# Logits inside the first normalisation, shared products inside the routing chain, the bias product in fp32r, and centring on ScalarE

## The diff under test

The first norm gets its own function, `normalise_and_score`. In it ScalarE centres the tiles, as `rstd * x - mean * rstd`, with the shift made by a small VectorE operation. The router's weights are split into a high and a low part, side by side in 32 columns, and TensorE multiplies them with `XH` and `XL` of each finished block between the transposes of later tiles; the last block's product is made in two pieces at the end. In routing, `up(0)` to `up(2)` run at the start and `up(3)` behind the first gates; `hidden` and `low_part` of the first two steps stand among the picks. The gates are split into high and low, stacked in 96 rows with `b3` split likewise, and multiplied in fp32r. The order of the remaining `up` and `down` is written out.

```diff
-            def centre(m):
-                dve.wait_ge(rstd_ready, m + 1)
-                nc.vector.tensor_scalar(g.X[:, m, :], source(m), mv[:, m, 0:1], rstd[:, m:m + 1], ALU.subtract,
-                                        ALU.mult).then_inc(x_ready, 1)
+            def shift(m):
+                dve.wait_ge(rstd_ready, m + 1)
+                nc.vector.scalar_tensor_tensor(out=moved[:, m:m + 1], in0=mv[:, m, 0:1], scalar=-1.0, in1=rstd[:, m:m + 1],
+                                               op0=ALU.mult, op1=ALU.mult).then_inc(shift_ready, 1)
...
+            for t in range(TILES + LAG + 1):
+                if t < TILES:
+                    stats_of(t)
+                if 1 <= t <= TILES:
+                    inverse_std(t - 1)
+                if t < TILES:
+                    variance(t)
+                if 1 <= t <= TILES:
+                    shift(t - 1)
+                if t > LAG:
+                    low_part(t - LAG - 1)
...
+            def centre(m):
+                act.wait_ge(shift_ready, m + 1)
+                nc.scalar.activation(g.X[:, m, :], pr[m % RING][:], ACT.Identity, bias=moved[:, m:m + 1],
+                                     scale=rstd[:, m:m + 1]).then_inc(x_ready, 1)
...
             act.wait_ge(eps_ready, 1)
             for t in range(TILES + LAG):
...
                 if t < TILES:
+                    deviation(t)
+                if t >= LAG:
+                    high_part(t - LAG)
+                if 1 <= t <= TILES:
+                    centre(t - 1)
+                if t >= 2 * PER_BLOCK and t % PER_BLOCK == 1:
+                    copy_scores(t // PER_BLOCK - 2)
+            copy_scores(BLOCKS - 1)
...
+            def products(out, first, last, chunks):
+                cols = slice(first * P, last * P)
+                for c in chunks:
+                    pe.matmul(out, both[:, c, :], g.XH[:, c, cols], start=(c == 0), stop=False)
+                    mm = pe.matmul(out, both[:, c, :], g.XL[:, c, cols], start=False, stop=(c == KC - 1))
+                return mm
...
+            for m in range(TILES):
+                if m + RING - 1 < TILES:
+                    turn_in(m + RING - 1)
+                turn(m)
+                if m >= PER_BLOCK and m % PER_BLOCK >= 2:
+                    half_score(m // PER_BLOCK - 1, m % PER_BLOCK - 2)
+                if m >= 2 * PER_BLOCK and m % PER_BLOCK == 1:
+                    turn_scores(m // PER_BLOCK - 2)
+            last_score()
+            turn_scores(BLOCKS - 2)
+            turn_scores(BLOCKS - 1)
...
-                        pe.matmul(py[j][:], gT[:, t * P:(t + 1) * P], b3[:], start=True, stop=False)
+                        pe.matmul(py[j][:], gT[:, t * P:(t + 1) * P], g.b3[:], start=True, stop=False)
...
-            pe.wait_ge(g.router_in, 32)
-            for n in range(2 * KC):
-                c, x = n // 2, (g.XH, g.XL)[n % 2]
-                for b in range(BLOCKS):
-                    mm = pe.matmul(plT[b * QUARTER:(b + 1) * QUARTER, :], rpad[:, c, :],
-                                   x[:, c, b * NB:(b + 1) * NB].bitcast(F32), start=(n == 0), stop=(n == 2 * KC - 1))
-            mm.then_inc(logits_T, 1)
             up(0)
-
-            pe.wait_ge(copied_T, 1)
-            for j in range(PER_BLOCK):
-                mm = pe.transpose(py[1][:, j * P:(j + 1) * P], lgT[:, j * P:(j + 1) * P], g.ident[:])
-            mm.then_inc(logits, 1)
             up(1)
+            up(2)
...
-            pe.wait_ge(gate_ready, BLOCKS)
-            pe.wait_ge(loaded, 112)
-            for q in range(STEPS):
-                if q >= 2:
-                    up(q)
-                if q:
-                    down(q - 1)
-            down(STEPS - 1)
+            for b in (0, 1, 3):
+                turn_gates(b)
+            up(3)
+
+            pe.wait_ge(placed, 1)
+            turn_gates(2)
+
+            down(0)
+            up(4)
+            down(1)
+            up(5)
+            down(2)
+            down(3)
+            up(6)
+            down(4)
+            up(7)
+            for q in (5, 6, 7):
+                down(q)
...
             pick(g2[:], gm2[:], GROUPS, geq[:], gkey[:])
+            hidden(0)
             do(nc.vector.tensor_tensor(keep[:], g1[:], g2[:], ALU.add))
...
+            low_part(0)
             pick(e1[:], ms2[:], EXPERTS, eq[:], key[:])
+            hidden(1)
...
+            low_part(1)
             dve.wait_ge(ranked, 1)
...
+            for n, b in enumerate((0, 1, 3)):
+                gate_low(n, b)
+            hidden(2)
+            gate_low(3, 2)
+            for q in range(2, STEPS):
+                if q > 2:
+                    hidden(q)
+                add(q - 2)
+                low_part(q)
+            add(STEPS - 2)
             add(STEPS - 1)
```

More of the change, by code:

```diff
@@ L667, in _, with normalise_and_score @@
             gather(STEPS - 1, LAST)
-def normalise(nc, g, tag, by_feature, out=None, quantise=False, gather=False, ahead=None):
+PAIR = 2 * EXPERTS
+def normalise_and_score(nc, a, g):
     with ExitStack() as ctx:
-        sb, ps, sem = scoped(nc, ctx, tag, reused=by_feature)
+        sb, ps, sem = scoped(nc, ctx, "ln1", reused=True)
+        RING, LAG = 4, 2
         stats = sb("stats", [P, TILES, 6])
@@ L682, in normalise @@
         eps = sb("eps", [P, 1])
[L683 to L705, removed]
@@ L706, in normalise @@
-        stats_ready, rstd_ready = sem("stats_ready"), sem("rstd_ready")
-        LAG = 3 if quantise else 2
-        block = ctx.enter_context(nc.Block())
[L711 to L726, removed]
+        moved = sb("moved", [P, TILES])
@@ new lines, in normalise_and_score @@
+        router = sb("router", [P, KC, EXPERTS])
+        both = sb("both", [P, KC, PAIR], F32R)
+        lgT = [sb(f"lgT{k}", [PAIR, NB]) for k in range(2)]
+        b3 = sb("b3", [P, DIM])
+        pr = [ps(f"pr{k}", [P, DIM]) for k in range(RING)]
+        pt = [ps(f"pt{k}", [P, KC, P]) for k in range(2)]
+        plT = ps("plT", [P, NB])
+        turned, x_ready, x_turned, hi_ready, lo_ready = (sem("turned"), sem("x_ready"), sem("x_turned"), sem("hi_ready"),
+                                                         sem("lo_ready"))
@@ new lines, in normalise_and_score @@
+        stats_ready, var_ready, std_ready, rstd_ready, eps_ready = (sem("stats_ready"), sem("var_ready"), sem("std_ready"),
+                                                                    sem("rstd_ready"), sem("eps_ready"))
+        router_in, router_hi, router_lo = sem("router_in"), sem("router_hi"), sem("router_lo")
+        b3_zero, b3_in, b3_hi, b3_lo, gate_set = sem("b3_zero"), sem("b3_in"), sem("b3_hi"), sem("b3_lo"), sem("gate_set")
+        logits_T, copied_T, logits = sem("logits_T"), sem("copied_T"), sem("logits")
@@ new lines, in normalise_and_score, with _ @@
+        shift_ready = sem("shift_ready")
+        block = ctx.enter_context(nc.Block())
+        @block.sync
+        def _(sp):
+            sp.dma_start(router[:], a["router_w"].rearrange("(c p) e -> p c e", p=P)).then_inc(router_in, 16)
+            sp.dma_start(g.router_b[:], a["router_b"].partition_broadcast(P)).then_inc(g.router_in, 16)
+            for s in range(2):
+                sp.dma_start(g.raw[s][:], a["w123"][EXPERTS + s]).then_inc(g.shared_in[s], 16)
+            sp.wait_ge(b3_zero, 1)
+            for k in range(3):
+                sp.dma_start(b3[k * PAIR:k * PAIR + MLPS, :], a["b3"]).then_inc(b3_in, 16)
@@ new lines, in _ @@
+        @block.gpsimd
+        def _(pool):
+            pool.memset(b3[:], 0.0).then_inc(b3_zero, 1)
+            pool.wait_ge(router_in, 16)
+            pool.tensor_scalar(both[:, :, 0:EXPERTS], router[:], 1.0, 0.0, ALU.mult, ALU.add).then_inc(router_hi, 1)
+            pool.wait_ge(router_hi, 1)
+            pool.tensor_tensor(both[:, :, EXPERTS:PAIR], router[:], both[:, :, 0:EXPERTS].bitcast(F32),
+                               ALU.subtract).then_inc(router_lo, 1)
+            pool.memset(g.gate[:, EXPERTS:MLPS, :], 1.0).then_inc(gate_set, 1)
+            pool.memset(g.gate[:, MLPS:PAIR, :], 0.0).then_inc(gate_set, 1)
+            for s in range(2):
+                pool.wait_ge(g.shared_in[s], 16)
+                pool.tensor_scalar(g.wh[s][:], g.raw[s][:, 0:WN], 1.0, 0.0, ALU.mult, ALU.add).then_inc(g.shared_hi, 1)
+                pool.wait_ge(g.shared_hi, s + 1)
+                pool.tensor_tensor(g.wl[s][:], g.raw[s][:, 0:WN], g.wh[s][:].bitcast(F32),
+                                   ALU.subtract).then_inc(g.shared_lo, 1)
+            pool.wait_ge(b3_in, 48)
+            pool.tensor_scalar(g.b3[:], b3[0:3 * PAIR, :], 1.0, 0.0, ALU.mult, ALU.add).then_inc(b3_hi, 1)
+            pool.wait_ge(b3_hi, 1)
+            low = slice(PAIR, 2 * PAIR)
+            pool.tensor_tensor(g.b3[low, :], b3[low, :], g.b3[low, :].bitcast(F32), ALU.subtract).then_inc(b3_lo, 1)
@@ L736, in turn_in, with turn @@
                 mm.then_inc(turned, 1)
[L738 to L754, removed]
+            def turn(m):
```

(217 more changed lines are left out.)

20 lines of the change are left out of this document (removed).

## The computation

```python
x = layernorm(x + ssm(x))                       # 2048 tokens x 512
x = layernorm(x + moe(x))
x = layernorm(x + attention(x))
x = layernorm(x + mlp(x))

def moe(x):
    logits = x @ router_w + router_b            # 16 experts
    scores = softmax(logits) + router_bias
    # best 2 of 4 groups by their maximum, then the best 2 experts in these
    gate = zeros.at[rows, idx].add(scores at idx)
    y = sum over e of gate[:, e, None] * ((silu(x @ w1[e] + b1[e]) * (x @ w2[e] + b2[e])) @ w3[e] + b3[e])
    z = (silu(x @ sw1 + sb1) * (x @ sw2 + sb2)) @ sw3 + sb3
    return y + z
```

## Baseline

| what | value |
|---|---|
| median time of 3 runs | 2013.06 us |
| profiled execution: own time / span | 2008.32 us / 2006.5 us |
| first normalisation, from its first to its last instruction | 483.1 to 520.9 us |
| starts of two centrings in a row, mid-stage | 2.11 us apart |
| routing and shared MLP, first TensorE instruction | 522.0 us |
| `up(0)` begins / logits turned / `up(1)` begins | 530.5 / 536.2 / 536.5 us |
| constants of routing landed | 528.2 us |
| first `down` begins | 566.9 us |
| a `down` output tile with / without bias product, start to start | 1.56 / 0.70 us |
| first instruction of the sorted experts | 641.6 us |

### Its profile

One profiled execution on the slowest core, in us unless ns is written; L12 is line 12 of the kernel. 1 busy time (PEld: TensorE's weight loads), 2 busy tenths in 40 slices (PEclk: granted clock), 3 DMA queues, 4 the chain that ended last, 5 costly groups with the idle time before them and its releaser, 6 DMA issues. The chain is left out here.

```text
span 2006.5 us, 24787 instructions
## 1 busy us (share of the span) xinstructions
PE 1722.0 (86%) x7795; PEld 1046.5 (52%) x7795; DVE 1564.7 (78%) x2843; ACT 831.1 (41%) x1400; POOL 761.2 (38%) x463
## 2 busy tenths in 40 slices
PE   4888879777679998699588888888879999999997
PEld 1232323223357887588233333333657788778786
DVE  6999999999645998761488888884877766766768
ACT  5647464443112776332067777776221111111112
POOL 4898989896061998510140000000003311321200
PEclk7999989999879999799699999999989999999999
DMA  4334242331044997764543333330000000000002
GB/s 137 101 110 127 84 140 83 98 84 49 8 162 159 382 410 309 253 220 188 154 123 89 93 91 94 94 90 5 1 32 32 32 1 32 32 30 3 1 1 84
DMA packets 110652, 211.60 MB, mean 105 GB/s; under 512 B 18889, under 2 KB 35657, under 8 KB 109627
## 3 DMA queue, kind: packets, MB, share of 16 engines
q1 hardware_dynamic: 105403, 193.23, 29.4%
q0 software_dynamic: 5120, 16.78, 2.6%
HBM read 144.87 MB, written 62.65 MB: 103 GB/s over the span
## 5 line engine op out<-in xcount | busy, mean ns | idle before, releaser
L2037 DVE TENSOR_REDUCE att_top<-att_first 128x1 f32<-128x512 f32 x512 | 332.4, 687 | 69.4 <-PE att_first L1917 61.9
L551 DVE TENSOR_TENSOR_SCAN ssm_h<-ssm_da,ssm_dbx 128x512 f32<-128x512 f32 x256 | 307.2, 1220 | 6.4 <-ACT ssm_da L421 6.1
L291 POOL TENSOR_TENSOR ssm_dbx<-ssm_u,ssm_bbc 128x2048 f32<-128x2048 f32 x63 | 285.1, 4525 | 47.7 <-DVE ssm_h L551 47.3
L634 PE MATMUL ssm_y<-ssm_hc,all_ident 128*128 128x512 f32 x396 | 226.3, 660 | 76.3 <-DVE ssm_hc L502 70.2
L1999 ACT ACTIVATE att_prob<-att_second 128x1024 f32<-128x1024 f32 x256 | 248.1, 1022 | 86.2 <-PE att_second L1937 80.9
L421 ACT ACTIVATE ssm_da<-ssm_dt,ssm_minus_a 128x512 f32<-128x512 f32 x256 | 176.7, 690 | 199.4 <-DVE ssm_h L551 199.1
L2291 POOL TENSOR_TENSOR pairs_raw<-pairs_raw,pairs_scales 128x512 f32<-128x512 f32 x42 | 42.2, 1039 | 503.5 <-DMA pairs_raw<-in_w 503.5
L2421 ACT ACTIVATE ffn_silu<-ffn_pg 128x256 f32<-128x256 f32 x112 | 43.0, 384 | 408.5 <-PE ffn_pg L129 408.5
L1917 PE MATMUL att_first<-att_ks,att_qs 48*128 48x512 f32 x512 | 133.4, 510 | 64.6 <-DVE att_top L2037 50.0
L127 PE MATMUL ffn_pg<-pairs_wh,last_XH 128*128 128x512 f32 x448 | 177.6, 396 | 1.7 <-PEq L2095 1.7
L128 PE MATMUL ffn_pg<-pairs_wl,last_XH 128*128 128x512 f32 x448 | 177.5, 396 | 0.0
(11 more groups left out here) (313 smaller groups left out, 3766.6 us busy)
## 6 DMA issues: line engine op xcount, KB each, us to landing
all_X<-in_w SPq DMA_DIRECT2D x33, 769.0 KB, 7.4
ssm_bbc<-brow_dram SPq DMA_DIRECT2D x64, 256.0 KB, 4.2
ssm_cbs<-crow_dram SPq DMA_DIRECT2D x58, 256.0 KB, 3.4
mlps_raw<-in_w SPq DMA_DIRECT2D x16, 769.0 KB, 7.3
att_qs<-qk_dram SPq DMA_DIRECT2D x192, 64.0 KB, 2.2
att_ks<-qk_dram SPq DMA_DIRECT2D x192, 64.0 KB, 2.2
sorted_x<-ssm_zero SPq DMA_DIRECT2D x47, 256.0 KB, 3.7
sorted_y<-exp_y SPq DMA_DIRECT2D x47, 256.0 KB, 7.6
```

The lines of the kernel that those rows point to most:

```text
L291: nc.gpsimd.tensor_tensor(dbx[:, n % 2], u[:, n // STATE % 2], bbc[:, n % RING, :].unsqueeze(1).to_broadcast([P, KC, NB]), ALU.mult).then_ ...
L551: nc.vector.tensor_tensor_scan(h[:, n % 2, c, :], da[:, i % 2, :], dbx[:, n % 2, c, :], 0.0, ALU.mult, ALU.add).then_inc(h_ready, 1)
L634: pe.matmul(y[:, c, :], g.ident[:], hc[:, k % 2, :], start=(m == 0), stop=(m == STATE - 1)).then_inc(y_own, 1)
L2037: nc.vector.tensor_reduce(top[w % 2][:, qt, item:item + 1], p_first[first_place(m) % FIRSTS][:], AX.X, ALU.max).then_inc(max_done, 1)
```

## Timing with the edit

New time over old: 0.9836, so faster.

The changed kernel takes 1976.99 us (median of 4 runs, 1976.22 to 1982.09), the kernel before 2012.21 us (median of 4); the ratio is 0.9836, 95% interval 0.9818 to 0.9854, so 33 us less. The two medians lie 35 us apart, and the profiled executions 32 us: 1976.22 us with a span of 1974.5 us, against 2008.32 us and 2006.5 us.

The account below looks back on a forecast made before the run. One chain bounds the stretch: 16 normalised tiles, logits, VectorE's routing chain, TensorE's remaining products. Routing ends near 608 instead of 641 (33 us), less 3 us for the experts, net 30 us: 1982 us, range 1970 to 1995.

Parts of the forecast that it names:

- the rival: Routing: only the earlier start of VectorE's chain counts and sets the end, TensorE's order being indifferent; no chance given.
- The sum: Whole change: routing ends near 608 instead of 641, 33 us less; 3 us returned by the experts, net 30 us.
- Normalisation: First normalisation: ScalarE's centring closes a loop of about 2.0 us a tile; nothing gained, 3 us lost on last logits.
- tiles of over 4 us: Slower case: low-clock transposes with logits between stretch the tile loop and experts' loads come late, 2022 us; slower: 0.03.
- Routing's chain: Routing on VectorE: starts near 525 instead of 536.8, costs about 5 us more, places near 554 instead of 559.7.
- Two up-projections: TensorE in routing: four up-projections done by the places instead of two, taking 2 x 5.6 us out of the later stretch.
- Bias products: TensorE in routing: fp32 bias products, 18.2 us busy, become single passes, 16 x (0.86 - 0.23) = 10 us.
- The wait between places and first down-projection: Routing: the wait after the places stays near 3 to 5 us.
- The experts' stage: Sorted experts: weights load only behind the scatters, the stage fills the DMA engines (share 0.98); returns about 3 us.

## Afterwards

### Why the prediction was right, and where its terms were off

Forecast were 1982 us (1970 to 1995), 30 us less than before; measured were 1976.99 us, 33 us less by the ratio and 32 us less in the profiled executions. The main cause of the gain is TensorE's work on the path through routing: 21.8 of the 31.7 us by which the experts begin earlier. With only the old order of routing put back (two up-projections after the gates instead of before them, ScalarE's and VectorE's steps following) the kernel took 1992.22 us, and the stretch from the first down-projection to the experts 63.4 instead of 51.7 us: 11.7 us. With only the bias products back in fp32 it took 1989.39 us, that stretch being 61.8 us: 10.1 us. By the two traces the places (each row's position in the experts' order) come 4.5 us earlier, the first down-projection begins another 4.1 us sooner behind them, and 1.3 us of the last stretch are left without a cause. So the rival, the earlier start of VectorE's chain, has a share of 4.5 us and not the whole.

With only the logits moved out from between the tiles to behind them the kernel took 1987.46 us and routing began 7.3 us later. These 7.3 us are no share of the 31.7: that order is not the one of before. The first up-projection begins at 534.2 us in it, at 530.5 before the change and at 526.9 after it. What fp32r alone, without the new place, gave the logits was not measured against the kernel before.

The medians of these three kernels lie 15.2, 12.4 and 10.5 us above the changed kernel's, about 3 us more each than the stretches; the unchanged stage behind the experts alone took from 1203.0 to 1206.1 us in the traces, so the stretches are the better measure.

**The sum: 33 us less at routing's end, 30 net.** The terms that the forecast writes down do not add up to 33: places 5.7 us earlier, 11.2 us for two up-projections and 10 us for the bias products make 27, and less the 3 us for the experts 24, which is about 1989 us. The total came near because some 6 us that no term gives were in the sum (the trace shows 4.1 us in the shorter wait and 1.3 us without a cause), and because the 3 us taken off for the experts never came. The two main terms were right; that the total is so close is in part luck.

**Normalisation: nothing gained per tile, 3 us lost at the end.** Right in kind. The new loop of centring (0.77 us, forecast 0.67), transposes and high part takes 2.02 us a tile at the high clock, against 2.11 before; but it has TensorE in it, and where the clock is at its low level it takes 2.47 us. The stage grew from 38.8 to 43.8 us, not by 3 but by 5: the last tile's transposes begin at 521.1 instead of 518.4 us, so 2.7 us were lost in the loop, and the other 2.3 behind it, on the last block's logits. The longest tile, at the low clock with logits in it, took 3.4 us; the tiles of over 4 us that the forecast named as its way to be slower were not reached. Centring put back on VectorE left the time where it was (1976.38 us), with the last transposes at 518.05 us and a stage of 40.5 us: ScalarE's centring gained nothing, and by the traces it cost about 3 us, which the times do not resolve.

**Routing's chain starts near 525, costs 5 us more, places near 554.** It started at 526.9, grew from 22.9 to 28.3 us, and the places came at 555.2. Half of the growth is a wait for constants: their loads are issued as routing begins and took about 6 us; the logits used to cover that. The rest is the shared MLP's steps among the picks, four where three were forecast, about 2.5 us. Whether loading the constants earlier would move the end was not tried.

**Two up-projections of 5.6 us taken out of the later stretch: 11 us.** 11.7 us by the run with the old order. Before, TensorE stood idle while VectorE picked experts and computed places (6.2 and 4.8 us of waiting in that run); now it multiplies there, and with the old order the places came no sooner. The kernel before shows the same two waits:

```profile
551.18 1.19 PE L1062 MATMUL route_py<-all_sums,route_upper 128*128 128x256 f32 x2 [8.81 <-DVE all_sums L1166]
...
559.96 1.88 PE L1071 MATMUL route_py<-all_ident,all_gate 128*18 128x128 f32 x8 [5.03 <-DVE all_at L1195]
```


**Bias products: 16 x (0.86 - 0.23) = 10 us.** 10.1 us by the run in fp32. In the changed kernel an output tile with its bias product starts 0.93 us after the one before it, where it was 1.56; without one it takes 0.70. The Trainium skill's page "FP8 and Floating Point Precision", section "TensorE Precision Notes", counts four passes for a true fp32 product; here the product cost 0.86 us in fp32 against 0.23 in fp32r, 3.7 times as much, which agrees roughly.

**The wait between places and first down-projection stays at 3 to 5 us.** It came out at 3.0 us, but "stays" was wrong: before it had been 7.1 us, as the times of the places and of the first down-projection before the change show. The first step's activation and its low part followed the places there, and TensorE waited for them; now those of the first two steps stand among the picks.

```profile
566.86 2.05 PE L1040 MATMUL route_py<-route_b,route_gT 128*128 128x512 f32 x2 [5.02 <-DVE route_hl L1211]
```


**The experts' stage gives 3 us back.** This is the step that failed. The reasoning was that weights loaded later would hold up a stage that fills the DMA engines (share 0.98). The stage took 161.4 us before and 161.3 after, although the loads of the first six weights were now issued only 3 to 9 us ahead of it instead of 22 to 28; in the four experiments it took 161.0 to 161.6 us. The same row that gave the DMA share has VectorE busy for 145.0 and GpSimd for 145.7 of 148 us: a saturated engine was read as the only one. After the change the DMA engines moved 394 GB/s in that stretch where they had moved 379, at a share of 1.00 and the same length: at a share of 0.98 they were not at their limit, and the later loads were caught up. Whether still later loads would cost time is not shown. That GpSimd or VectorE sets it is what the row suggests; no run changed it.

### What to carry to other kernels

When a long serial chain on one engine leaves the main engine idle, look for independent work of later stages that can be put in those pauses: the two up-projections that fill the pauses here, 5.6 us each, came whole off the later stretch (11.7 us). Before moving an operation to a less busy engine, write out the loop that it closes; a hand-off loop through TensorE can be as long as the busy time that was saved, and it feels TensorE's clock. Before blaming one saturated resource for a stage, read all the columns of its row. And add the terms of a forecast up before writing down its total.

### What the runs showed of the hardware

A small VectorE operation with two SBUF inputs was held until a GpSimd operation ended. The shift (128x1, 0.13 us when alone) in the timeline of the changed kernel, and in that of the run with TensorE's old order:

```profile
490.84 3.44 POOL L726 TENSOR_TENSOR mlps_wl<-mlps_raw,mlps_wh 128x1536 fp32r<-128x1536 f32 x1
...
493.27 1.02 DVE L818 SCALAR_TENSOR_TENSOR ln_moved<-ln_mv,ln_rstd 128x1 f32<-128x1 f32 x1
```

```profile
493.22 3.45 POOL L726 TENSOR_TENSOR mlps_wl<-mlps_raw,mlps_wh 128x1536 fp32r<-128x1536 f32 x1
...
493.50 3.18 DVE L818 SCALAR_TENSOR_TENSOR ln_moved<-ln_mv,ln_rstd 128x1 f32<-128x1 f32 x1
```

490.84 + 3.44 = 494.28 and 493.27 + 1.02 = 494.29; 496.67 and 496.68 in the second. VectorE's statistics (one input, in PSUM) and its low parts (one input of two in PSUM) ran at 0.69 us beside the same GpSimd operations. The Trainium skill's page "SBUF — State Buffer", section "Who interferes with whom", says that a VectorE instruction with two SBUF inputs contends with a GpSimd instruction that reads SBUF, and that the port pair which the two share is an exclusive lock; these traces agree.

The time of an fp32r product follows its columns down to 128. TensorE's timeline of the last block's logits in the changed kernel, at the high clock, two products of each width in a row:

```profile
522.21 0.39 PE L756 MATMUL ln_plT<-later_XH,ln_both 128*32 128x512 f32 x1
522.43 0.39 PE L757 MATMUL ln_plT<-later_XL,ln_both 128*32 128x512 f32 x1
...
523.35 0.33 PE L756 MATMUL ln_pr<-later_XH,ln_both 128*32 128x384 f32 x1
523.52 0.34 PE L757 MATMUL ln_pr<-later_XL,ln_both 128*32 128x384 f32 x1
...
524.16 0.22 PE L756 MATMUL ln_pr<-later_XH,ln_both 128*32 128x128 f32 x1
524.23 0.22 PE L757 MATMUL ln_pr<-later_XL,ln_both 128*32 128x128 f32 x1
```

They start 0.22, 0.17 and 0.07 us apart, so cutting the last block into a piece of 384 and one of 128 columns cost nothing to speak of.
